# Gate, up and down products of ten row tiles issued as two halves in consecutive steps of a score loop

## The chip, the cores and the metric

One core of one Trainium2 chip. The metric is device time in microseconds (us), median of the runs. Engines: TensorE (PE), its weight loads (PEld), VectorE (DVE), ScalarE (ACT), GpSimd (POOL), and the DMA queue of SyncE (SP).

## The reference

An input `x` of 2048 rows by 128 goes through an attention-like layer and a quantised feed-forward layer, each added to its input and normalised:

```python
x_proj = silu(x @ W1 + b1); u, v, q, k = split(x_proj, 4)
scores = q k^T per head (16 heads of 8)            # 2048 x 2048 for each head
attn = silu(scores) / S                            # no softmax
y = layernorm((attn v) * u, gamma, beta) @ W2 + b2
x = layernorm(x + y)
gate, up = fp4_linear(x, w_gate), fp4_linear(x, w_up)      # 128 -> 352
x = layernorm(x + fp4_linear(silu(gate) * up, w_down))     # 352 -> 128
```

`fp4_linear` quantises its activations and weights in blocks of 16 to the values of a four-bit float.

## The kernel before

The program is written by hand for each engine, with semaphores between them. Its middle is one loop of 256 **steps** (`STEPS`, line 68), the same on TensorE and ScalarE. The query rows are cut into chunks (`WIDTHS`, line 26): six wide ones of 256 rows, then four narrow ones of 128. A wide chunk takes 32 steps, a narrow one 16 (`BEGIN` holds the step with which each begins: 0, 32, 64 and so on to 192, then 208, 224, 240). In step `at`, TensorE issues

- `scores(at)` (line 452): two groups n = 2·at and 2·at+1 of bf16 matmuls. Each fills two PSUM banks of 512 columns. There are three such pairs (`SB`), so group n first waits until ScalarE has finished group n-3 (`attn_ready`);
- `times_v(at-2)` (line 471): eight fp32 matmuls, attention times v, of the step two back (`LAG`), into bank 6 or 7, alternating from chunk to chunk;
- then, if the table `JOB_AT` has one, `job(at)` (line 503): a piece of the other work, put into whichever of banks 6 and 7 is spare.

ScalarE applies silu to each score group, 128x1024 (line 672, through the helper on line 611). A job whose result ScalarE takes (in the loop over tiles that is the gate alone) it takes in the step after the job's, between the two score groups of that step (line 673).

The rest of the network is done for row tiles of 128 rows. Tiles 0 to 9 (`WIDE` = 10) belong to wide chunks 0 to 4, and each is worked on during the chunk after its own, two tiles a chunk. Six jobs make a tile, at offsets from the chunk's first step: `EVEN` and `ODD`, lines 91 and 92. The job `y` is zu transposed and zu times W2; DVE then makes statistics, POOL the reciprocal root, DVE the quantised x. `xqT` transposes it (DVE copies it out), `gate` and `up` are four strips of 32 rows of output each, one matmul of 352 columns to a strip; DVE multiplies silu(gate) by up and quantises. `hqT` transposes the result in three pieces, and `down` is three accumulating sets of four strips, 128 columns each, added up by DVE and normalised. Tiles 10 to 14 have six jobs in some 12 steps each during the narrow chunks (lines 94 to 97), and tile 15 comes after the loop.

An fp32 matmul of the program stands in the trace as two MATMUL records, so a gate job of four has eight.

Each job has one spare bank, and the next may be in the same bank: `job(at)` begins with `wait_job(k - 1)` (line 488), which waits until the engine that takes the job before has read it: ScalarE for a gate (`job_by_act`), DVE for the others (`job_by_vec`). TensorE issues in order, so what is behind such a wait in its program waits too. `wait_spare` (line 495) makes the first `times_v` of a chunk wait for the last job in its bank. DVE's program follows the same table (line 909): for each step first `take_av` (attention times v of the finished chunk, times u, into `zu`, two steps into the next chunk), then its part of the job. Of a tile's chain, `to_out` (line 834) waits on DVE for `down` and then for POOL.

Of the kernel before, what the change touches and what calls it, by code (L numbers as in the profile page):

```python
# [12 lines left out]
P = 128  # L13
# [26 lines left out]
def build(nc, x, W1, b1, W2, b2, gamma, beta, w_gate, w_up, w_down, out):  # L40
    _, S, D = x.shape
    FF = w_gate.shape[0]
# [15 lines left out]
    FT = [(0, P), (P, P), (2 * P, FF - 2 * P)]  # L58
# [21 lines left out]
    def spare_bank(at):  # L80

        return 13 - AV[STEPS[at - LAG][0]] if at >= LAG else 7
# [6 lines left out]
    TAIL = KT - 1  # L89
    WIDE, DENSE = KT - 6, KT - 2  # L90
    EVEN = {"y": 3, "xqT": 7, "gate": 9, "up": 11, "hqT": 15, "down": 17}
    ODD = {"y": 18, "xqT": 22, "gate": 24, "up": 26, "hqT": 30, "down": 31}
    TILE_AT = {t: (BEGIN[t // 2 + 1], ODD if t % 2 else EVEN) for t in range(WIDE)}
    for t in range(WIDE, DENSE):
        TILE_AT[t] = (BEGIN[WIDE // 2 + 1] + LAG + 12 * (t - WIDE),
# [2 lines left out]
    JOB_AT = {at: (kind, i, None) for at, (kind, i) in PREP_AT.items()}  # L98
    for t, (base, offsets) in TILE_AT.items():
        JOB_AT |= {base + d: (kind, 0, t) for kind, d in offsets.items()}  # L100
    JOBS = [JOB_AT[at] for at in sorted(JOB_AT)]
    JOB_BANK = [spare_bank(at) for at in sorted(JOB_AT)]
    job_no = {job: k for k, job in enumerate(JOBS)}
    ACT_JOBS = [k for k, (kind, i, tile) in enumerate(JOBS)
                if kind in ("k", "q", "v", "u") or (kind == "gate" and tile is not None)]
    VEC_JOBS = [k for k in range(len(JOBS)) if k not in ACT_JOBS]

# [8 lines left out]
    with ExitStack() as ctx:  # L116
        def sb(name, shape, dt=F32):
            return ctx.enter_context(nc.sbuf_tensor(name, shape, dt))

        def sem(name):  # L120
            return ctx.enter_context(nc.semaphore(name))
# [26 lines left out]
        w2_centred = sb("w2_centred", [D, D])  # L148
# [4 lines left out]
        wgate_t = sb("wgate_t", [D, FF])  # L153
        wup_t = sb("wup_t", [D, FF])
        wdown_t = sb("wdown_t", [P, 3, D])
# [26 lines left out]
        xqT = sb("xqT", [D, 2, P])  # L182


        TAIL_SMALL, TAIL_GATE, TAIL_UP = (6, 7), (0, 4), (1, 5)
# [21 lines left out]
        tail_y, tail_xqT, tail_xqT_copied = sem("tail_y"), sem("tail_xqT"), sem("tail_xqT_copied")  # L207
        tail_gate, tail_silu, tail_up = sem("tail_gate"), sem("tail_silu"), sem("tail_up")
        tail_hqT, tail_hqT_copied, tail_down = sem("tail_hqT"), sem("tail_hqT_copied"), sem("tail_down")
# [170 lines left out]
        def _(pe):  # L380
            def mm(to, lhsT, rhs, start=True, stop=True):
                return pe.matmul(to, lhsT, rhs, start=start, stop=stop, skip_group_check=True)  # L382

            def columns(n, strips):

                step = 32 if strips else n
                return [slice(a, min(a + step, n)) for a in range(0, n, step)]

            def mm_rows(bank, a, lhsT, rhs, n, m=P, strips=True, **kw):
                for rows in columns(m, strips):  # L390
                    last = mm(ps[rows, bank, a:a + n], lhsT[:, rows], rhs, **kw)
                return last
# [5 lines left out]
            def turn_in_strips(bank, a, src):  # L398
                return mm_rows(bank, a, src, ident[:, :], P)
# [19 lines left out]
            for i, row in enumerate((b1u_row[0:1, 0:D], b1_permuted_row[0:1, 0:D], b1_permuted_row[0:1, D:2 * D])):  # L419
                last = mm(ps[:, 6, i:i + 1], row, ones_row[0:1, 0:1])  # L420
            last.then_inc(b1_made, 1)
            before = {}
            for n, (kind, start, w, bank) in enumerate(HEAD):
# [3 lines left out]
                if kind == "xT":  # L427
                    pe.wait_ge(x_loaded[X_LOADS.index((start, w))], 16)
                    for i in range(w // P):
                        last = pe.transpose(ps[:, bank, i * P:(i + 1) * P], x_sb[:, start // P + i, :], ident[:, :])  # L430
                else:
                    pe.wait_ge(head_act, max(k for k, job in enumerate(HEAD)
                                             if job[0] == "xT" and job[1] < start + w) + 1)
                    if kind == "v":
# [3 lines left out]
                        last = project_v(bank, 0, strips=False)  # L438
                    else:
                        pe.wait_ge(w1_qk_ready, 1 if kind == "k" else 2)  # L440
                        last = project(bank, kind, start, w, strips=False)
# [29 lines left out]
            def times_v(at):  # L471
                c, g, i = STEPS[at]
                w = WIDTHS[c]
                pe.wait_ge(attn_ready, 2 * (at + 1))
                if c == g == 0 and i % TPC == 0:
                    pe.wait_ge(v_padded, i // TPC + 1)
                if g == i == 0:
                    wait_spare(AV[c], at + LAG)
                for k, m in enumerate(ms(c, g)):
                    for a in range(2):  # L480
                        for half in range(2):
                            cols = slice(32 * (2 * half + a), 32 * (2 * half + a) + 32)
                            last = mm(ps[cols, AV[c], 0:w], v_pad[:, i, m, cols],
                                      attn[:, at % RING, a, half, k * w:(k + 1) * w],
                                      start=(m == M_ORDER[0] and i == 0), stop=(m == M_ORDER[-1] and i == KT - 1))
                last.then_inc(av_done, 1)
# [13 lines left out]
                else:  # L500
                    pe.wait_ge(head_act, head_last[bank] + 1)

            def job(at):
                kind, i, tile = JOB_AT[at]
                k = job_no[(kind, i, tile)]
                bank = JOB_BANK[k]
                if k:
                    wait_job(k - 1)
                else:
                    pe.wait_ge(head_act, head_last[bank] + 1)  # L510
                if at >= BEGIN[1] + LAG:

                    pe.wait_ge(av_taken, STEPS[at - LAG][0])
                if tile is not None:
                    last = behind(kind, tile, bank)
                elif kind == "u":
                    last = project(bank, kind, i * CH, CH)
                elif kind in ("q", "k"):
                    last = project(bank, *UNITS[unit_no[(kind, i)]])
                elif kind == "v":  # L520
                    last = project_v(bank, i)
                elif kind == "w2":
                    pe.wait_ge(consts_ready, 1)
                    pe.wait_ge(w2_ready, 1)
                    mm_rows(bank, 0, mean_mat, w2_gamma[:, :], D)
                    mm_rows(bank, D, beta_mat, w2_sb[:, :], D, stop=False)
                    last = mm_rows(bank, D, ones_row, b2_row[:, :], D, start=False)
                elif kind == "down":
                    pe.wait_ge(wq_ready, 3)
                    for t, (f0, fn) in enumerate(FT):  # L530
                        last = turn(bank, t * P, wdown_n[:, f0:f0 + fn], P, fn)
                else:
                    pe.wait_ge(wq_ready, 1 if kind == "gate" else 2)
                    src = wgate_n if kind == "gate" else wup_n
                    for t, (f0, fn) in enumerate(FT):
                        last = turn(bank, f0, src[0:fn, t, :], fn)
                last.then_inc(job_made, 1)

            def y_of(tile, small, off):

                c = chunk_of(tile)
                z = zu[:, tile * P - Q0[c]:(tile + 1) * P - Q0[c]]
                turn_in_strips(small, off, z)
                return mm_rows(small, off + P, z, w2_centred[:, :], P)

            def hqT_of(r, bank):
                for t, (f0, fn) in enumerate(FT):
                    last = turn(bank, t * P, r.xn[:, f0:f0 + fn], P, fn)
                return last

            def down_of(r, small, off):
                for t, (f0, fn) in enumerate(FT):
                    last = mm_rows(small, off, r.hqT[0:fn, t, :], wdown_t[0:fn, t, :], D, start=(t == 0), stop=(t == 2))
                return last

            def behind(kind, tile, bank):
                r = ROWS[tile % 2]
                if kind == "y":
                    return y_of(tile, bank, 0)
                if kind == "xqT":  # L560
                    pe.wait_ge(xq_ready, tile + 1)
                    return turn_in_strips(bank, 0, r.xn[:, 0:D])
                if kind == "gate":
                    return mm_rows(bank, 0, xqT[:, tile % 2, :], wgate_t[:, :], FF)
                if kind == "up":
                    return mm_rows(bank, 0, xqT[:, tile % 2, :], wup_t[:, :], FF)
                if kind == "hqT":
                    pe.wait_ge(hq_ready, tile + 1)
                    return hqT_of(r, bank)
                return down_of(r, bank, 0)  # L570

            for at in range(len(STEPS)):
                scores(at)
                if at >= LAG:
                    times_v(at - LAG)
                if at in JOB_AT:
                    job(at)
            for at in range(len(STEPS) - LAG, len(STEPS)):
# [6 lines left out]
            keep_warm("y")  # L585
            pe.wait_ge(av_taken, len(WIDTHS))
            for i in range(KT - TAIL):
                y_of(TAIL + i, TAIL_SMALL[i], 0).then_inc(tail_y, 1)
            keep_warm("xqT")
            for i, r in enumerate(TAIL_ROWS):  # L590
                pe.wait_ge(xq_ready, TAIL + i + 1)
# [11 lines left out]
            keep_warm("down")  # L603
            for i, r in enumerate(TAIL_ROWS):
                pe.wait_ge(tail_hqT_copied, i + 1)
                down_of(r, TAIL_SMALL[i], 0).then_inc(tail_down, 1)

        @block.scalar
        def _(act):
# [359 lines left out]
```

## Time and profile before

| | us |
|---|---|
| median of 3 runs | 527.5 (527.36 to 527.96) |
| profiled execution | 526.95 |
| its span, first to last instruction | 524.9 |
| PE busy | 502.4 (96%) |
| ACT busy | 491.4 (94%) |
| DVE busy | 210.9 (40%) |
| POOL busy | 63.2 (12%) |

The span is the profiler's, from the first instruction to the last; the time of an execution has some 2 us around it. Matmuls are pipelined and their records overlap, as do ScalarE's: the start of a record is its dispatch, and the rate of an engine is read from the ends of its records.

### The profile page before, as it was taken

How to read it: one execution, taken by the hardware profiler on the slowest of the kernel's cores; microseconds unless marked ns; L12 is line 12 of the kernel's file. 1: busy time of each engine (PE TensorE's matmuls, PEld its weight loads, DVE VectorE, ACT ScalarE, POOL GpSimd, SP SyncE). 2: the span in 40 equal slices, each digit the busy share in tenths (PEclk: the TensorE clock that was granted, in tenths of full speed). 3: DMA queues.
4: the chain of work that ended last, by engine and by line, in shares of the span. 5: the costliest groups of instructions: out<-in, count | busy, mean ns of one | idle time of the engine just before them, and what ended most of it. 6: DMA issues, size and time to landing. Idle time of an engine off the chain costs nothing.

```text
span 524.9 us, 20049 instructions
## 1 busy us (share of the span) xinstructions
PE 502.4 (96%) x9056; PEld 265.2 (51%) x9056; DVE 210.9 (40%) x621; ACT 491.4 (94%) x558; POOL 63.2 (12%) x152
## 2 busy tenths in 40 slices
PE   7799999999999999999999999999999999999996
PEld 4453344444443444444443444444477777777753
DVE  4655552243433332243433332333343354544344
ACT  3899999999999999999999999999999999999920
POOL 6950000001010100101010100101010110101010
PEclk9999999999999999999999999999999999999999
DMA  4881240000000000000000000000000000000000
GB/s 125 229 186 33 62 121 2 1 3 6 2 7 2 7 2 8 1 2 7 2 8 1 7 1 7 1 3 8 1 9 4 9 9 3 10 2 9 4 7 6
DMA packets 13583, 12.12 MB, mean 23 GB/s; under 512 B 1589, under 2 KB 12858, under 8 KB 13498
## 3 DMA queue, kind: packets, MB, share of 16 engines
q1 hardware_dynamic: 12650, 9.05, 6.8%
q0 software_dynamic: 704, 1.66, 1.3%
q8 instruction: 71, 1.16, 0.9%
q10 hardware_dynamic: 144, 0.13, 0.1%
q14 instruction: 14, 0.11, 0.1%
HBM read 1.92 MB, written 1.05 MB: 6 GB/s over the span
## 4 chain that ended last, share of the span: by engine, by line
ACT 49%; PE 33%; issue 12%; DVE 3%; DMA 1%; POOL 1%; SPq 0%; POOLq 0%; DVEq 0%; ACTq 0%
ACT attn L611 48%; PE ps L382 31%; PE ps L396 2%; PE ps L430 1%; DMA k_stack<-parts 1%; POOL rstd_b L370 1%; DMA xn_b<-in_L_attn_b 0%; ACT feat L611 0%; DVE stats_b L780 0%; DVE parts L717 0%; POOL ve_b L369 0%; DVE mv_b L782 0%; DVE x_b L785 0%; ACT v_sb L611 0%; DVE magic_b L860 0%
## 5 line engine op out<-in xcount | busy, mean ns | idle before, releaser
L611 ACT ACTIVATE attn<-ps 128x1024 f32<-128x1024 f32 x512 | 478.4, 1195 | 3.5 <-PE ps L382 3.2
L382 PE MATMUL ps<-attn,v_pad 128*32 128x256 f32 (+1 forms) x5120 | 274.5, 341 | 0.4 <-DVE wdown_t L905 0.3
L382 PE MATMUL ps<-q_stack,k_stack 64*128 64x256 bf16 (+1 forms) x2560 | 173.7, 251 | 10.7 <-ACT attn L611 1.2
L382 PEld LDWEIGHTS ps<-attn,v_pad 128*32 128x32 f32 x5120 | 132.4, 109 | 80.2 <-issue 39.6
L382 PEld LDWEIGHTS ps<-q_stack,k_stack 64*128 64x128 bf16 x2560 | 78.4, 94 | 134.8 <-ACT attn L611 89.0
L369 POOL TENSOR_TENSOR ve_a<-mv_a,eps_col 128x1 f32<-128x1 f32 x24 | 4.5, 189 | 268.3 <-DVE mv_a L782 268.3
L830 DVE TENSOR_TENSOR gate_a<-gate_a,ps 128x352 f32<-128x352 f32 x8 | 4.2, 521 | 55.6 <-PE ps L382 55.6
L369 POOL TENSOR_TENSOR ve_b<-mv_b,eps_col 128x1 f32<-128x1 f32 x24 | 4.6, 190 | 175.6 <-DVE mv_b L782 175.6
L830 DVE TENSOR_TENSOR gate_b<-gate_b,ps 128x352 f32<-128x352 f32 x7 | 3.6, 521 | 47.0 <-PE ps L382 47.0
L382 PE MATMUL ps<-zeros 128*128 128x512 bf16 x63 | 15.7, 399 | 1.2 <-DVE zeros L851 1.2
L717 DVE CAST parts<-feat 128x512 bf16<-128x512 f32 (+1 forms) x10 | 6.8, 683 | 23.9 <-ACT feat L611 23.9
L370 POOL TENSOR_TENSOR rstd_a<-ve_a,minus_half 128x1 f32<-128x1 f32 x24 | 13.2, 549 | 1.9
L370 POOL TENSOR_TENSOR rstd_b<-ve_b,minus_half 128x1 f32<-128x1 f32 x24 | 13.2, 548 | 1.9
L382 PE MATMUL ps<-wgate_t,xqT 128*32 128x352 f32 (+1 forms) x122 | 12.5, 460 | 0.0
L382 PE MATMUL ps<-wup_t,xqT 128*32 128x352 f32 (+1 forms) x122 | 12.4, 459 | 0.0
L785 DVE TENSOR_SCALAR x_b<-x1p_b,mv_b,rstd_b 128x128 f32<-128x128 f32 x16 | 5.5, 346 | 14.9 <-POOL rstd_b L370 14.9
L785 DVE TENSOR_SCALAR x_a<-x1p_a,mv_a,rstd_a 128x128 f32<-128x128 f32 x16 | 5.5, 346 | 14.9 <-POOL rstd_a L370 14.9
L838 DVE COPY hqT_a<-ps 128x256 f32<-128x256 f32 x8 | 3.4, 425 | 19.2 <-PE ps L396 19.2
L844 DVE TENSOR_TENSOR x1p_a<-ps,x_a 128x128 f32<-128x128 f32 x8 | 2.3, 292 | 21.2 <-PE ps L382 21.2
L382 PE MATMUL ps<-xT,w_qk 128*32 128x512 f32 (+3 forms) x56 | 10.3, 553 | 0.5 <-ACT xT L642 0.5
L382 PEld LDWEIGHTS ps<-zeros 128*128 128x128 bf16 x63 | 6.1, 102 | 8.4 <-issue 1.4
L780 DVE BATCH_NORM_STATS2 stats_a<-ps 128x6 f32<-128x128 f32 x8 | 2.4, 298 | 19.1 <-PE ps L382 19.1
(153 smaller groups left out, 346.5 us busy)
## 6 DMA issues: line engine op xcount, KB each, us to landing
k_stack<-parts SPq DMA_DIRECT2D x18, 128.0 KB, 4.3
q_stack<-parts SPq DMA_DIRECT2D x18, 128.0 KB, 2.4
q_stack<-uT SPq DMA_DIRECT2D x2, 448.0 KB, 7.4
x_sb<-in_L_attn_x SPq DMA_DIRECT2D x3, 256.0 KB, 3.6
k_stack<-parts SPq DMA_DIRECT2D x10, 64.0 KB, 3.3
k_stack<-uT POOLq DMA_DIRECT2D x2, 320.0 KB, 4.6
q_stack<-parts SPq DMA_DIRECT2D x8, 64.0 KB, 2.0
out<-x_a SPq DMA_DIRECT2D x8, 64.0 KB, 1.6
```

Source lines behind the costliest of these rows:

```text
L369: link(pool.tensor_tensor(r.ve[:, :], r.mv[:, which, 1:2], eps_col[:, :], ALU.add))
L370: pool.tensor_tensor(r.rstd[:, which:which + 1], r.ve[:, :], minus_half[:, :], ALU.pow).then_inc(rstd_ready, 1)
L382: return pe.matmul(to, lhsT, rhs, start=start, stop=stop, skip_group_check=True)
L396: return pe.transpose(ps[0:m, bank, a:a + n], src[:, 0:m], ident[0:n, 0:n])
L430: last = pe.transpose(ps[:, bank, i * P:(i + 1) * P], x_sb[:, start // P + i, :], ident[:, :])
L611: return act.activation(to, frm, ACT.Silu, **kw)
L717: dve.tensor_copy(p[:, 0, :], f).then_inc(split_done, 1)
L780: dve.bn_stats(r.stats[:, :], src)
L785: return dve.tensor_scalar(to, src, r.mv[:, which, 0:1], r.rstd[:, which:which + 1], ALU.subtract, ALU.mult)
L830: dve.tensor_tensor(r.gate[:, :], r.gate[:, :], ps[:, bank, 0:FF], ALU.mult).then_inc(job_by_vec, 1)
L838: dve.tensor_copy(r.hqT[:, 0:2, :].rearrange("p t n -> p (t n)"), ps[:, bank, 0:2 * P])
L844: dve.tensor_tensor(r.x1p[:, :], ps[:, bank, 0:D], r.x1[:, :], ALU.add).then_inc(job_by_vec, 1)
```

## The change

The gate, up and down jobs of tiles 0 to 9 are issued in two parts: the first in the step before the job's own, the second in its own step. A gate or up is cut into columns 0 to 175 and 176 to 351; a down into its first set of four strips, and the other two. The waits that stood in front of the job (`wait_job(k - 1)` and that on `av_taken`) now stand in front of the first part; there is none between the parts. `job_made` is counted after the second. The down of the odd tiles moves from offset 31 to offset 32, which is the first step of the next chunk, so that its first half is at 31. The jobs of tiles 10 to 14 stay in one step each, but their gate and up are issued as two sets of four matmuls of 176 columns. The y, xqT and hqT jobs are as they were, and the step in which ScalarE takes a gate is too.

```diff
-    ODD = {"y": 18, "xqT": 22, "gate": 24, "up": 26, "hqT": 30, "down": 31}
+    ODD = {"y": 18, "xqT": 22, "gate": 24, "up": 26, "hqT": 30, "down": 32}
...
+    FIRST_AT = {at - 1: at for at, (kind, i, tile) in JOB_AT.items()
+                if tile is not None and tile < WIDE and kind in ("gate", "up", "down")}
...
+            def wait_bank(at, k, bank):
+
                 if k:
                     wait_job(k - 1)
                 else:
...
                 if at >= BEGIN[1] + LAG:
 
                     pe.wait_ge(av_taken, STEPS[at - LAG][0])
-                if tile is not None:
-                    last = behind(kind, tile, bank)
+
+            def first_half(at):
+
+                kind, i, tile = JOB_AT[at]
+                k = job_no[(kind, i, tile)]
+                wait_bank(at - 1, k, JOB_BANK[k])
+                behind(kind, tile, JOB_BANK[k], 0)
+
+            def job(at):
...
+                if at not in FIRST_AT.values():
+                    wait_bank(at, k, bank)
+                if tile is not None and at in FIRST_AT.values():
+                    last = behind(kind, tile, bank, 1)
+                elif tile is not None:
+                    if kind in ("y", "gate", "up", "down"):
+                        behind(kind, tile, bank, 0)
+                    last = behind(kind, tile, bank, 1)
...
-                    return mm_rows(bank, 0, xqT[:, tile % 2, :], wgate_t[:, :], FF)
+                    return mm_rows(bank, some.start, xqT[:, tile % 2, :], wgate_t[:, some], FF // 2)
...
-                return down_of(r, bank, 0)
+                return down_part(r, bank, (1, 2) if second else (0,))
 
             for at in range(len(STEPS)):
                 scores(at)
                 if at >= LAG:
                     times_v(at - LAG)
+                if at in FIRST_AT:
+                    first_half(FIRST_AT[at])
                 if at in JOB_AT:
                     job(at)
```

On TensorE, between the xqT and hqT jobs of a tile of a wide chunk (here the first odd one), before. Rows with `q_stack,k_stack` are a step's scores, those with `attn,v_pad` its times_v:

```order
L382 MATMUL ps<-q_stack,k_stack 128x256 x8
L382 MATMUL ps<-attn,v_pad 32x256 x8
L382 MATMUL ps<-q_stack,k_stack 128x256 x8
L382 MATMUL ps<-attn,v_pad 32x256 x8
L382 MATMUL ps<-wgate_t,xqT 32x352 x4
L382 MATMUL ps<-q_stack,k_stack 128x256 x8
L382 MATMUL ps<-attn,v_pad 32x256 x8
L382 MATMUL ps<-q_stack,k_stack 128x256 x8
L382 MATMUL ps<-attn,v_pad 32x256 x8
L382 MATMUL ps<-wup_t,xqT 32x352 x4
L382 MATMUL ps<-q_stack,k_stack 128x256 x8
```

And the same place in the change:

```order
L387 MATMUL ps<-q_stack,k_stack 128x256 x8
L387 MATMUL ps<-attn,v_pad 32x256 x8
L387 MATMUL ps<-wgate_t,xqT 32x176 x4
L387 MATMUL ps<-q_stack,k_stack 128x256 x8
L387 MATMUL ps<-attn,v_pad 32x256 x8
L387 MATMUL ps<-wgate_t,xqT 32x176 x4
L387 MATMUL ps<-q_stack,k_stack 128x256 x8
L387 MATMUL ps<-attn,v_pad 32x256 x8
L387 MATMUL ps<-wup_t,xqT 32x176 x4
L387 MATMUL ps<-q_stack,k_stack 128x256 x8
L387 MATMUL ps<-attn,v_pad 32x256 x8
L387 MATMUL ps<-wup_t,xqT 32x176 x4
```

The step without a job between gate and up is gone: the first half of up stands in the step right behind the second half of gate, and in front of the scores of the step after.

On TensorE at the end of a wide chunk, before: the last two pieces of the hqT of the odd tile, its down in the chunk's last step, and the first steps of the next chunk:

```order
L396 MATMUL ps<-ident,xn_b 128x128 x2
L396 MATMUL ps<-ident,xn_b 96x128
L382 MATMUL ps<-q_stack,k_stack 128x256 x8
L382 MATMUL ps<-attn,v_pad 32x256 x8
L382 MATMUL ps<-wdown_t,hqT_b 32x128 x12
L382 MATMUL ps<-q_stack,k_stack 128x256 x8
L382 MATMUL ps<-attn,v_pad 32x256 x8
```

And in the change:

```order
L401 MATMUL ps<-ident,xn_b 128x128 x2
L401 MATMUL ps<-ident,xn_b 96x128
L387 MATMUL ps<-q_stack,k_stack 128x256 x8
L387 MATMUL ps<-attn,v_pad 32x256 x8
L387 MATMUL ps<-wdown_t,hqT_b 32x128 x4
L387 MATMUL ps<-q_stack,k_stack 128x256 x8
L387 MATMUL ps<-attn,v_pad 32x256 x8
L387 MATMUL ps<-wdown_t,hqT_b 32x128 x8
L387 MATMUL ps<-q_stack,k_stack 128x256 x8
```

Two thirds of down have moved behind the scores of the next chunk's first step, and so has all that DVE and POOL do with it.

## Rows read from the trace of the kernel before

**Rows 1.** The page, its part 1: busy time, share of the span and instructions.

```profile
PE 502.4 (96%) x9056; PEld 265.2 (51%) x9056; DVE 210.9 (40%) x621; ACT 491.4 (94%) x558; POOL 63.2 (12%) x152
```

**Rows 2.** ScalarE by stretches: us, ACT busy, PE clock, DMA share, GB/s.

```profile
143.17:202.57 59.40, 59.40 (x68) 1.00 0.02 4
...
380.76:501.00 120.24, 118.74 (x134) 1.00 0.03 6
```

**Rows 3.** Timeline, even tile, gate and up: start, us, engine, operation [idle before].

```profile
156.46 0.40 PE L382 MATMUL ps<-ident,xn_a 128*32 128x128 f32 x8
156.79 0.68 PE L382 MATMUL ps<-q_stack,k_stack 64*128 64x256 bf16 x8
...
160.12 0.78 PE L382 MATMUL ps<-wgate_t,xqT 128*32 128x352 f32 x8
160.83 0.61 PE L382 MATMUL ps<-q_stack,k_stack 64*128 64x256 bf16 x8
161.37 1.07 PE L382 MATMUL ps<-attn,v_pad 128*32 128x256 f32 x16
162.38 0.61 PE L382 MATMUL ps<-q_stack,k_stack 64*128 64x256 bf16 x8
162.92 1.07 PE L382 MATMUL ps<-attn,v_pad 128*32 128x256 f32 x16
163.80 0.78 PE L382 MATMUL ps<-wup_t,xqT 128*32 128x352 f32 x8
```

**Rows 4.** Timeline of ScalarE alone around the silu of that gate.

```profile
161.27 1.26 ACT L611 ACTIVATE attn<-ps 128x1024 f32<-128x1024 f32 x1
162.19 0.70 ACT L611 ACTIVATE gate_a<-ps 128x352 f32<-128x352 f32 x1
162.53 3.10 ACT L611 ACTIVATE attn<-ps 128x1024 f32<-128x1024 f32 x3
```

**Rows 5.** Timeline, odd tile: ScalarE's silu of the gate, and TensorE's steps there.

```profile
189.23 1.07 PE L382 MATMUL ps<-attn,v_pad 128*32 128x256 f32 x16
190.10 0.65 ACT L611 ACTIVATE gate_b<-ps 128x352 f32<-128x352 f32 x1
...
190.44 2.13 ACT L611 ACTIVATE attn<-ps 128x1024 f32<-128x1024 f32 x2
```

**Rows 6.** Timeline, a job behind ScalarE's silu of the job before (line 490).

```profile
19.23 0.70 ACT L611 ACTIVATE feat<-ps,b_col 128x512 f32<-128x512 f32 x1
...
19.98 0.27 PEld L382 LDWEIGHTS ps<-w_sb,xT 128*32 128x32 f32 x12 [2.04 <-ACT feat L611]
```

**Rows 7.** Timeline, a job behind DVE's quantised x: one wait more.

```profile
184.13 0.29 DVE L762 TENSOR_TENSOR xn_b<-xn_b,scale_b 128x128 f32<-128x128 f32 x1
184.54 0.19 PEld L382 LDWEIGHTS ps<-ident,xn_b 128*32 128x32 f32 x8 [0.53 <-issue]
184.57 0.43 PE L382 MATMUL ps<-ident,xn_b 128*32 128x128 f32 x8
```

**Rows 8.** Timeline at the end of a wide chunk, where scores come late.

```profile
202.13 0.33 PEld L382 LDWEIGHTS ps<-q_stack,k_stack 64*128 64x128 bf16 x8 [0.20 <-issue]
```

**Rows 9.** ScalarE alone in one-row windows, at the same place.

```profile
200.38 2.28 ACT L611 ACTIVATE attn<-ps 128x1024 f32<-128x1024 f32 x2
201.29 2.31 ACT L611 ACTIVATE attn<-ps 128x1024 f32<-128x1024 f32 x2
```

**Rows 10.** The tile attn, 143 to 261 us: durations min, median, max.

```profile
L611 ACT ACTIVATE attn<-ps x129: 1018/1218/1405, 141.9 to 260.7; 128x1024 f32<-128x1024 f32 x129
```

**Rows 11.** Timeline from the last down behind a wide chunk to the y of tile 10.

```profile
380.45 0.29 DVE L844 TENSOR_TENSOR x1p_b<-ps,x_b 128x128 f32<-128x128 f32 x1 [1.61 <-PE ps L382]
...
382.26 0.34 DVE L785 TENSOR_SCALAR x_b<-x1p_b,mv_b,rstd_b 128x128 f32<-128x128 f32 x1 [0.93 <-POOL rstd_b L370]
383.56 0.42 DVE L776 SCALAR_TENSOR_TENSOR zu<-ps,uT 128x256 f32<-128x256 f32 x1 [0.96 <-PE ps L382]
...
384.89 0.40 PE L382 MATMUL ps<-ident,zu 128*32 128x128 f32 x8
```

More of the change, by code:

```diff
@@ L100, in build @@
         JOB_AT |= {base + d: (kind, 0, t) for kind, d in offsets.items()}
+    FIRST_AT = {at - 1: at for at, (kind, i, tile) in JOB_AT.items()
+                if tile is not None and tile < WIDE and kind in ("gate", "up", "down")}
+    assert not FIRST_AT.keys() & JOB_AT.keys()
+    assert all(spare_bank(at - 1) == spare_bank(at) for at in FIRST_AT.values())
     JOBS = [JOB_AT[at] for at in sorted(JOB_AT)]
@@ L501, in wait_spare @@
                     pe.wait_ge(head_act, head_last[bank] + 1)
[L503 to L506, printed above, removed]
+            def wait_bank(at, k, bank):
                 if k:
@@ L513, in job @@
                     pe.wait_ge(av_taken, STEPS[at - LAG][0])
-                if tile is not None:
-                    last = behind(kind, tile, bank)
+            def first_half(at):
[4 more added lines that the diff above has]
+            def job(at):
+                kind, i, tile = JOB_AT[at]
+                k = job_no[(kind, i, tile)]
+                bank = JOB_BANK[k]
+                if at not in FIRST_AT.values():
[6 more added lines that the diff above has]
+                    last = behind(kind, tile, bank, 1)
                 elif kind == "u":
@@ L537, in job, with y_half, y_of @@
                 last.then_inc(job_made, 1)
-            def y_of(tile, small, off):
+            def y_half(tile, bank, second):
                 c = chunk_of(tile)
                 z = zu[:, tile * P - Q0[c]:(tile + 1) * P - Q0[c]]
-                turn_in_strips(small, off, z)
-                return mm_rows(small, off + P, z, w2_centred[:, :], P)
+                if second:
+                    return mm_rows(bank, P, z, w2_centred[:, :], P)
+                return turn_in_strips(bank, 0, z)
+            def y_of(tile, bank):
+                y_half(tile, bank, 0)
+                return y_half(tile, bank, 1)
             def hqT_of(r, bank):
@@ L549, in hqT_of, with down_part, behind @@
                 return last
-            def down_of(r, small, off):
-                for t, (f0, fn) in enumerate(FT):
-                    last = mm_rows(small, off, r.hqT[0:fn, t, :], wdown_t[0:fn, t, :], D, start=(t == 0), stop=(t == 2))
+            def down_part(r, bank, ts):
+                for t in ts:
+                    fn = FT[t][1]
+                    last = mm_rows(bank, 0, r.hqT[0:fn, t, :], wdown_t[0:fn, t, :], D, start=(t == 0), stop=(t == 2))
                 return last
-            def behind(kind, tile, bank):
+            def behind(kind, tile, bank, second):
                 r = ROWS[tile % 2]
+                some = slice(FF // 2 * second, FF // 2 * (second + 1))
                 if kind == "y":
-                    return y_of(tile, bank, 0)
+                    return y_half(tile, bank, second)
                 if kind == "xqT":
@@ L563, in behind @@
                 if kind == "gate":
-                    return mm_rows(bank, 0, xqT[:, tile % 2, :], wgate_t[:, :], FF)
+                    return mm_rows(bank, some.start, xqT[:, tile % 2, :], wgate_t[:, some], FF // 2)
                 if kind == "up":
-                    return mm_rows(bank, 0, xqT[:, tile % 2, :], wup_t[:, :], FF)
+                    return mm_rows(bank, some.start, xqT[:, tile % 2, :], wup_t[:, some], FF // 2)
                 if kind == "hqT":
@@ L587, in _ @@
             for i in range(KT - TAIL):
-                y_of(TAIL + i, TAIL_SMALL[i], 0).then_inc(tail_y, 1)
+                y_of(TAIL + i, TAIL_SMALL[i]).then_inc(tail_y, 1)
             keep_warm("xqT")
@@ L605, in _ @@
                 pe.wait_ge(tail_hqT_copied, i + 1)
-                down_of(r, TAIL_SMALL[i], 0).then_inc(tail_down, 1)
+                down_part(r, TAIL_SMALL[i], (0, 1, 2)).then_inc(tail_down, 1)
         @block.scalar
```

## The prediction

> **What bounds the kernel now.** I read the page first: TensorE is busy for 96% of the span and ScalarE for 94% [rows 1]. That does not say which one sets the pace, and an average over the span can't. So the second view is ScalarE cut into stretches, one for each wide chunk. Between 143.17 and 202.57 us it is busy for all of 59.40 us [rows 2], and the other chunks of this kind read alike. Five of them (steps 32 to 191) carry the ten tiles whose jobs the change cuts. A busy engine can still be fed late, so the third view is its pace. Starts of its records run ahead of the work, so ends count. In [rows 4] three score groups end at 162.53 + 3.10 = 165.63 and the gate before them at 162.19 + 0.70 = 162.89: 2.74 us, 0.915 each. The gate itself takes from the end of the group before (161.27 + 1.26 = 162.53) to 162.89, or 0.36. Sixty-four groups at 0.917 and two gates at 0.36 make 59.4, which is the whole chunk. **ScalarE bounds the wide chunks, without a gap**: however TensorE's jobs are spread, there is almost nothing to win there.
>
> TensorE on the other hand has room. A step without a job takes it 162.38 - 160.83 = 1.55 us [rows 3] against ScalarE's 1.83. A gate or up adds 0.6 and makes that step late, but groups are made up to three ahead, and the steps behind make it good.
>
> How late may a score group be? [Rows 8, 9] show the one place in a wide chunk where it is just too late: the down of the odd tile pushes the scores of the next chunk's first step to 202.13. Their first silu is the second of the two in the lower of [rows 9], so it ends at 201.29 + 2.31 = 203.60. The silu before it ends at 200.38 + 2.28 = 202.66, so at pace it would have ended at 203.58. So a group ends no sooner than 203.60 - 202.13 = 1.47 us after its matmuls start. This includes the shortest duration of such a silu, 1.02 [rows 10]; I take 0.44 + 1.02 = 1.46. The loss there is about 0.02 a chunk.
>
> **The change, part by part.**
>
> *Halving the gate and up.* The eight records of a 352-column job take 160.83 - 160.12 = 0.71 us until the next scores start, and those of the 128-column xqT 156.79 - 156.46 = 0.33 [rows 3]. A job is two rounds of four strips, so that is 0.38 for 2 x 224 columns, 0.85 ns a column, and about 0.12 for changing to the scores. A half therefore takes 0.30 + 0.12 = 0.42. Two halves cost 0.84 in place of 0.71, but TensorE has 0.28 to spare a step: nothing. The added waits on already met semaphores: nothing, for the same reason. In the jobs of tiles 10 to 14 both halves stand together, so the change to scores is paid once: nothing, though ScalarE is idle there for 1.5 of 120.24 us [rows 2]; these gaps stay.
>
> *The first half of up, one step earlier.* This is the term that counts. It needs the spare bank, so it waits for ScalarE's silu of the gate. ScalarE takes the gate in the step after the gate's own, which is now the very step that holds the first half of up. Call the end of that silu T (162.89 in [rows 4]). In that step TensorE starts times_v at 161.37 [rows 3], and would start the half 163.80 - 162.92 = 0.88 later, at 162.25. T is 0.6 us after that, and the second half of gate, shorter by 0.29, makes TensorE arrive earlier still. So TensorE waits some 0.9 us, and behind the wait are the scores of the next step, which before started at 162.38. In the odd tile T is 190.10 + 0.65 = 190.75, and times_v starts at 189.23 [rows 5]: the same.
>
> What is late then, by T:
> - T to the first weight load: 0.05. A wait of this kind stands in [rows 6]: the silu ends at 19.93, the load starts at 19.98. The upper bound is [rows 7], 184.42 to 184.54 = 0.12, where a second wait comes in between. I take 0.05, since this one is the same wait.
> - Weight load to matmul: 0.03 [rows 7]. Half of up until the scores start: 0.42.
> - Scores until the end of their silu: 1.46.
>
> That is T + 1.96. At pace it ends two groups after T: 1.83 (162.89 to 165.63 less one group; 190.75 to 192.57 in the odd tile). **The stall is 0.13 us for each tile, 1.3 for ten.** The next step's scores start 0.54 + 0.88 + 0.42 = 1.84 later and leave at most 0.01 more; after it TensorE gains 0.28 a step and is level again before hqT. The bounds: with the wait at 0.12 in place of 0.05 it is 0.20 a tile; with a half at exactly 0.71 / 2 = 0.36 it is 0.07.
>
> At this place a rule of the Trainium skill gives another figure. The trace has 1.02 us as the shortest silu of 1024 columns [rows 10]. ScalarE: Activation LUTs, Rules for kernel authors, budgets about 0.3 us for an ACTIVATE and about 0.83 ns an element. That makes an estimate of 1.15 us, and by it the stall would be 0.26 a tile, 2.6 in all. The trace has the duration itself, so the sum goes by that.
>
> *The first half of gate, one step earlier.* It waits for DVE's copy of xqT, one step after xqT instead of two. hqT and down of the odd tile already stand so, and scores and times_v, 1.5 us, lie between. Nothing. *The first half of down* waits for DVE's two copies of hqT in the same way: nothing.
>
> *The last two thirds of down after the chunk's end.* The scores that were late at 202.13 come 0.4 earlier. The 0.02 are saved, five times: -0.1. On DVE, down's addition moves by at most one step of TensorE, 1.55 us, from 380.45 to 382.0 in the last such chunk, where the distance to the next y is shortest. Its chain to the end of the normalisation lasts 382.60 - 380.45 = 2.15, so `take_av` starts at 384.15 in place of 383.56 and ends at 384.57. The y of tile 10 is at 384.89 [rows 11]: 0.3 of cover is left. If it were gone, y would be late by some tenths in a step where TensorE has as much to spare.
>
> **The sum**: 1.3 - 0.1 = +1.2 us. The profiled execution's 526.95 becomes 528.15. It lay 0.55 under the median, so the median goes from 527.5 to **528.7**. A measurement of this kernel can tell about 0.2% (1.05 us) from no change, so the forecast is only just on the slow side of that.
>
> **Rivals.**
>
> *A, the wait is covered, no change.* If ScalarE's shortest path is 0.13 shorter than I add up (the half nearer 0.36, the signal faster), only the 0.1 at the chunk's ends is left, or a stall under 0.1 a tile. For it: each of my four pieces is read at another place, and the margin is a few per cent of them. Against: they were read where the same engines do the same thing. Time: 527.4 to 528.5. It decides where T to scores is under 0.37 us.
>
> *B, faster.* The smoother load lets TensorE never fall behind, and the stalls go that TensorE's long jobs cause. For it: halves put at most 0.30 + 0.12 in one step, and the tightest place behind even tiles (down, then y) gains 0.1. Against: [rows 2] show one loss in a wide chunk, and it is worth 0.02. The point from which it decides is a gap of over 0.2 a chunk, and there is none. Time: 527.4 at best unless the narrow chunks' 1.5 us shrink too (526.4), whose jobs stay in place.
>
> *C, the wait is dearer.* The wait on `job_by_act` takes 0.12 as in [rows 7] or more, or an idle TensorE starts more slowly: 0.20 to 0.26 a tile, 529.4 to 530. For it: TensorE is empty when T comes. Against: [rows 6] is that case too and took 0.05.
>
> **How the numbers follow.** The forecast's own range is 528.5 to 529.2 (0.11 to 0.18 a tile), chance 0.45. A has 0.35, and C 0.12, B 0.08. The 0.2% line at 528.55 lies at the edge of A, so slower gets the forecast and C, 0.57; of B only a third is a gain of more than 0.2%, 0.03; the rest, 0.40, is within 0.2%. The range that leaves out 2 in 10 goes from inside A to inside C: 527.5 to 529.6.
>
> **What would show it.** In the changed kernel's waits TensorE should stand behind ScalarE's gate in the step after each gate of tiles 0 to 9, for about 0.9 us, ten times. The silu of the score group two after each gate should start anew, with a duration of 1.02 instead of 1.28, and each wide chunk should be 59.6 us. The late scores at the chunk's ends should be gone. I am wrong if chunks stay at 59.4, if TensorE doesn't wait there, or if the time outside the wide chunks moves by more than 0.2 us.

## The result, and the profile after

| | kernel before | changed kernel |
|---|---|---|
| median of 20 runs each | 528.0 us | 529.79 us |
| ratio, with its 95% interval | | 1.0027 (1.0016 to 1.0038) |
| profiled execution | 526.95 | 529.22 |
| its span | 524.9 | 527.2 |

The ratio is 1.4 us of slow-down, between 0.85 and 2.0; the two medians are 1.8 us apart, which lies in that interval. The forecast was +1.2. As a plain time the forecast missed: 529.79 is above its own 528.5 to 529.2 and above the wide range of 527.5 to 529.6. Half a microsecond of the miss is in its starting point: it was made from a median of three runs of the kernel before, 527.5, and over 20 runs that kernel's median is 528.0. The ratio is what compares the two kernels, and 527.5 with 1.4 on top is 528.9.

**The chunks.** ScalarE by stretches in the changed kernel, as [rows 2]. Each begins with the first score group of a wide chunk:

```profile
144.35:203.97 59.62, 59.60 (x67) 1.00 0.02 4
203.97:263.60 59.63, 59.62 (x67) 1.00 0.02 5
```

A wide chunk has grown from 59.40 to 59.62 us. By the ends of the records, before rounding, it is 0.228 each and 1.14 for five. ScalarE is still shown as busy for nearly all of it, because its records overlap. A gap of this size shows in ends alone.

**One tile.** The timeline of the changed kernel where [rows 3] and [rows 4] are in the one before:

```profile
161.42 0.48 PE L387 MATMUL ps<-wgate_t,xqT 128*32 128x176 f32 x8
...
162.38 1.07 PE L387 MATMUL ps<-attn,v_pad 128*32 128x256 f32 x16
163.34 0.83 ACT L641 ACTIVATE gate_a<-ps 128x352 f32<-128x352 f32 x1
...
164.22 0.16 PEld L387 LDWEIGHTS ps<-wup_t,xqT 128*32 128x32 f32 x8 [1.26 <-ACT gate_a L641]
164.23 0.51 PE L387 MATMUL ps<-wup_t,xqT 128*32 128x176 f32 x8 [0.78 <-ACT gate_a L641]
164.66 0.33 PEld L387 LDWEIGHTS ps<-q_stack,k_stack 64*128 64x128 bf16 x8 [0.28 <-issue]
...
165.21 1.07 PE L387 MATMUL ps<-attn,v_pad 128*32 128x256 f32 x16
```

And ScalarE alone in a window of one or two rows:

```profile
163.34 0.83 ACT L641 ACTIVATE gate_a<-ps 128x352 f32<-128x352 f32 x1
163.69 2.44 ACT L641 ACTIVATE attn<-ps 128x1024 f32<-128x1024 f32 x2
```

Read it in order of time. TensorE has issued its times_v by 163.26 (162.38 + 0.88) and stands until the silu of the gate ends at 163.34 + 0.83 = 164.17. The first weight load follows at 164.22, the scores at 164.66, and the second of the two silus behind the gate ends at 163.69 + 2.44 = 166.13. That is 1.96 us after the gate by the rounded rows and 1.95 before rounding, where 1.83 is ScalarE's pace (1.834 in the kernel before). So 0.115 us are lost at these first scores. The second scores behind the wait are late by a little more: with T for the end of the gate's silu, the fourth group after it ends at T + 3.79 in all ten tiles, against T + 3.67 before. **The stall is 0.12 us a tile.** Ten of them, less 0.016 saved at the end of each of five chunks, are the 1.14. The odd tile reads the same:

```profile
191.42 0.73 ACT L641 ACTIVATE gate_b<-ps 128x352 f32<-128x352 f32 x1
...
192.20 0.16 PEld L387 LDWEIGHTS ps<-wup_t,xqT 128*32 128x32 f32 x8 [1.15 <-ACT gate_b L641]
```

The waits of the changed kernel, weight loads only (us in total, times, longest), have a new releaser, ten times:

```profile
PEld ps L387 <- ACT gate_a L641: 6.3, 5, 1.3
PEld ps L387 <- ACT gate_b L641: 5.8, 5, 1.2
```

These 12.1 us are how long the weight path was empty in front of ten halves. TensorE would have stood for most of that time elsewhere: its waits for ScalarE to free the banks of a score group have shrunk, first the kernel before, then the changed one:

```profile
PEld ps L382 <- ACT attn L611: 90.1, 246, 0.8
PEld ps L387 <- ACT attn L641: 63.4, 193, 0.8
```

ScalarE loses 1.2 us by it.

**Why the span grew by 2.3.** Step 32, where the first of the five chunks begins, comes 1.06 us later than before (84.71 against 83.65), in code that the change does not touch. The five chunks add 1.14. From there to the end the two kernels differ by 0.04 us: 120.45 and 120.49 for the rest of the loop, and 22.69 behind it in both. All engines by ten-microsecond stretches: the length, busy time and count of PE, PEld, DVE, ACT and POOL, then TensorE's granted clock, DMA share and GB/s. First the kernel before, then the changed one:

```profile
10.00:20.00 10.00, 7.62 (x52) 4.28 (x50) 7.37 (x15) 7.42 (x12) 8.97 (x14) 1.00 0.71 191
20.00:30.00 10.00, 9.27 (x178) 4.92 (x180) 5.38 (x7) 8.52 (x11) 9.19 (x15) 1.00 0.90 225
```

```profile
10.00:20.00 10.00, 7.31 (x49) 4.18 (x47) 7.86 (x14) 7.01 (x12) 8.96 (x14) 1.00 0.75 193
20.00:30.00 10.00, 9.42 (x144) 4.63 (x148) 4.34 (x6) 8.24 (x11) 9.44 (x15) 0.83 0.82 208
```

The granted clock was 0.83 between 20 and 30 us in this execution: for a third of the stretch it was at 1.2 GHz in place of 2.4. TensorE had been busy for 7.31 of the ten us before. The start differs from run to run (below), so spans of single executions don't measure the change. The chunks do.

### The profile page after: what moved, and what is told of

Same layout as the page of the kernel before. It is cut to its first block, busy times and chain, and to the rows that moved or that the text cites. A ratio compares the mean times of both kernels' runs of the same rounds, so it can differ in the third digit from the quotient of the medians.

```text
span 527.2 us, 20527 instructions
## 1 busy us (share of the span) xinstructions
PE 500.3 (95%) x9294; PEld 275.7 (52%) x9296; DVE 210.4 (40%) x621; ACT 492.8 (93%) x558; POOL 63.8 (12%) x152
## 4 chain that ended last, share of the span: by engine, by line
PE 40%; ACT 40%; issue 14%; DVE 3%; DMA 1%; POOL 1%; SPq 0%; POOLq 0%; DVEq 0%; ACTq 0%
ACT attn L641 38%; PE ps L387 38%; PE ps L401 1%; DMA k_stack<-parts 1%; PE ps L435 1%; POOL rstd_b L375 1%; ACT gate_b L641 0%; DMA xn_b<-in_L_attn_b 0%; ACT feat L641 0%; ACT gate_a L641 0%; DVE parts L747 0%; DVE stats_b L810 0%; POOL ve_b L374 0%; DVE mv_b L812 0%; DVE x_b L815 0%
## 5 line engine op out<-in xcount | busy, mean ns | idle before, releaser
L387 PE MATMUL ps<-q_stack,k_stack 64*128 64x256 bf16 (+1 forms) x2560 | 169.1, 251 | 7.8 <-DMA q_stack<-parts 1.3
L387 PEld LDWEIGHTS ps<-q_stack,k_stack 64*128 64x128 bf16 x2560 | 81.6, 94 | 110.6 <-ACT attn L641 58.7
L387 PE MATMUL ps<-wup_t,xqT 128*32 128x176 f32 (+1 forms) x242 | 14.5, 318 | 7.2 <-ACT gate_a L641 3.9
L387 PE MATMUL ps<-wgate_t,xqT 128*32 128x176 f32 (+1 forms) x242 | 14.4, 314 | 0.2 <-ACT xqT L708 0.2
L387 PEld LDWEIGHTS ps<-wup_t,xqT 128*32 128x32 f32 (+1 forms) x242 | 7.0, 110 | 14.2 <-ACT gate_a L641 6.3
L387 PEld LDWEIGHTS ps<-wgate_t,xqT 128*32 128x32 f32 (+1 forms) x242 | 8.0, 111 | 4.1 <-ACT xqT L708 0.4
```

## Experiments

Each was run beside the kernel before: 8 to 12 executions of each version (4 of act_late) against 26 or 31 of that kernel. "Chunk" is the wide chunk of steps 64 to 95, from the first dispatch of one to that of the next, as in [rows 2].

| run | ratio (95% interval) | chunk, us |
|---|---|---|
| kernel before | 1 | 59.40 |
| the change | 1.0027 (1.0016 to 1.0038) | 59.62 |
| act_early | 0.9994 (0.9983 to 1.0005) | 59.38 |
| act_late | 1.0187 (1.0169 to 1.0205) | 61.45 |
| up_only | 1.0025 (1.0015 to 1.0035) | 59.64 |
| up_whole | 0.9993 (0.9980 to 1.0007) | 59.38 |
| up_first64 | 1.0017 (1.0004 to 1.0030) | 59.63 |
| up_first288 | 1.0052 (1.0035 to 1.0070) | 59.98 |
| y14_later | 0.9976 (0.9961 to 0.9990) | 59.40 |
| y14_act_early | 0.9977 (0.9962 to 0.9991) | 59.38 |

### act_early: the silu of the gate sooner, TensorE's program unchanged

```diff
-                    if a == 0 and at - 1 in JOB_AT:
+                    if a == 0 and at - 1 in JOB_AT and at - 1 not in FIRST_AT.values():
                         job(at - 1)
+                    if a == 1 and at in FIRST_AT.values():
+                        job(at)
```

> The change, but ScalarE takes the gate of tiles 0 to 9 at the end of the gate's own step, one score group sooner; TensorE's program is that of the change. Theory W (all of the cost is TensorE's wait for the silu of the gate in front of the first half of up): the silu ends 0.92 us sooner, TensorE comes to the half after that, no wait, wide chunks of 59.38 us, total about 0.1 us under the kernel before. Rival H (the cost is in TensorE's longer program: twice the matmuls in gate and up, more changes between jobs and scores, more waits): TensorE's program is unchanged, so 59.6 us a chunk and +1.2 us remain.

The timeline of this kernel, at the even tile of the chunk of steps 64 to 95:

```profile
161.10 0.94 ACT L641 ACTIVATE gate_a<-ps 128x352 f32<-128x352 f32 x1
161.16 1.07 PE L387 MATMUL ps<-attn,v_pad 128*32 128x256 f32 x16
...
162.09 0.16 PEld L387 LDWEIGHTS ps<-wup_t,xqT 128*32 128x32 f32 x8 [0.34 <-ACT gate_a L641]
```

The silu ends at 162.04, and TensorE reaches the half just then: by its own pace it would start it at 161.16 + 0.88 = 162.04, and it starts it at 162.09. The chunk is 59.38 us, and its expected figure was 59.38. The whole cost of the change is gone from the chunks, and the ratio has 1 in its interval, with every instruction that it added to TensorE still there. Rival H falls.

### act_late: the silu one score group later

```diff
-                    if a == 0 and at - 1 in JOB_AT:
+                    if a == 0 and at - 1 in JOB_AT and at - 1 not in FIRST_AT.values():
                         job(at - 1)
+                    if a == 1 and at - 1 in FIRST_AT.values():
+                        job(at - 1)
```

> The change, but ScalarE takes the gate of tiles 0 to 9 one score group later than the change does; TensorE's program is that of the change. Theory W: the silu ends T + 0.92, but only one group in place of two is then left until the late one is due, so the stall is 0.13 + 0.92 = 1.04 us a tile, wide chunks of 61.5 us, +10.3 us over the kernel before. Rival H: no dependence on the place of the silu, +1.2 us.

ScalarE alone in short windows of this kernel:

```profile
165.17 0.84 ACT L641 ACTIVATE gate_a<-ps 128x352 f32<-128x352 f32 x1
166.94 1.02 ACT L641 ACTIVATE attn<-ps 128x1024 f32<-128x1024 f32 x1 [0.92 <-PE ps L387]
```

The silu ends at 166.01 and the next score group, which is the late one here, at 166.94 + 1.02 = 167.96, where 166.93 was due: 1.03 us. The chunk is 61.45, 2.05 more than before, and the ratio is 1.7 to 2.1%, or 8.9 to 10.8 us, against 10.3 expected. The silu comes 0.92 us later and costs 0.92 us more, one for one.

### up_only and up_whole: the parts of the change apart

up_only, from the change:

```diff
-    ODD = {"y": 18, "xqT": 22, "gate": 24, "up": 26, "hqT": 30, "down": 32}
+    ODD = {"y": 18, "xqT": 22, "gate": 24, "up": 26, "hqT": 30, "down": 31}
-                if tile is not None and tile < WIDE and kind in ("gate", "up", "down")}
+                if tile is not None and tile < WIDE and kind in ("up",)}
```

> The kernel before with only the up jobs of tiles 0 to 9 in two halves over two steps; gate and down are whole, the odd down is back at offset 31. Theory W: the whole cost is here, 0.13 us a tile, +1.3 us over the kernel before, and the 0.02 us at the ends of the chunks are still lost. Rival H, or a rival D (the later down of the odd tile delays DVE): at most a third of the cost, +0.4 us, or none.

up_whole, from the change:

```diff
-                if tile is not None and tile < WIDE and kind in ("gate", "up", "down")}
+                if tile is not None and tile < WIDE and kind in ("gate", "down")}
```

> The change with up whole again in its own step; gate and down of tiles 0 to 9 in halves, the odd down at offset 32. Theory W: no wait for the silu of the gate, wide chunks of 59.38 us, 0.1 us under the kernel before. Rival H: two thirds of +1.2 us remain, +0.8 us. Rival D: all of it remains.

ScalarE by stretches, the chunk of steps 64 to 95 of up_only and then that of up_whole:

```profile
145.04:204.68 59.64, 59.62 (x68) 1.00 0.02 4
```

```profile
143.57:202.95 59.38, 59.38 (x68) 1.00 0.02 4
```

Up alone has the whole cost, and the 0.02 us above the change's 59.62 are those at the end of the chunk. Gate and down in halves, with the odd down in the next chunk, cost nothing and give 0.02 a chunk. Rival D falls as well. The ratio of up_whole, 0.9993, has 1 in its interval: the gain of 0.1 us is seen in the chunks and not in the times.

### up_first64 and up_first288: another place for the cut

```diff
                 some = slice(FF // 2 * second, FF // 2 * (second + 1))
+                if kind == "up" and tile < WIDE:
+                    some = slice(64, FF) if second else slice(0, 64)
...
-                    return mm_rows(bank, some.start, xqT[:, tile % 2, :], wup_t[:, some], FF // 2)
+                    return mm_rows(bank, some.start, xqT[:, tile % 2, :], wup_t[:, some], some.stop - some.start)
```

> The change, with the up of tiles 0 to 9 cut after column 64 in place of 176. Theory W with both scores counted: the first part is 0.19 us shorter, so the scores of the next step are no longer late (T + 1.76 against T + 1.83), but the second part is 0.19 longer, and the scores behind it end at T + 3.79 where T + 3.67 is due: the same stall of 0.12 us, one step later, wide chunks of 59.62 us, +1.2 us over the kernel before. Rival F (only the part in front of the first scores counts, so a small first part is free): 59.38 us a chunk, no cost.

The timeline of up_first64 from the first part of up:

```profile
164.84 0.32 PE L387 MATMUL ps<-wup_t,xqT 128*32 128x64 f32 x8 [0.78 <-ACT gate_a L643]
165.09 0.61 PE L387 MATMUL ps<-q_stack,k_stack 64*128 64x256 bf16 x8
165.63 1.07 PE L387 MATMUL ps<-attn,v_pad 128*32 128x256 f32 x16
166.51 0.67 PE L387 MATMUL ps<-wup_t,xqT 128*32 128x288 f32 x8
167.11 0.61 PE L387 MATMUL ps<-q_stack,k_stack 64*128 64x256 bf16 x8
```

ScalarE alone, the two silus that end with that of the last scores shown:

```profile
166.44 2.13 ACT L643 ACTIVATE attn<-ps 128x1024 f32<-128x1024 f32 x2
```

For up_first288 the same two slices are cut at 288:

> The change, with the up of tiles 0 to 9 cut after column 288 in place of 176. Theory W: 112 columns more in two rounds are 0.19 us more between the silu of the gate and the scores of the next step, which end at T + 2.13 where T + 1.83 is due: 0.30 us a tile, wide chunks of 59.98 us, +2.9 us over the kernel before. Rival (the cost is that of stopping and starting TensorE, whatever is behind the wait): 59.62 us a chunk, +1.2 us.

With 288 in place of 64, the first part and the scores behind it:

```profile
163.65 0.69 PE L387 MATMUL ps<-wup_t,xqT 128*32 128x288 f32 x8 [0.78 <-ACT gate_a L643]
164.28 0.61 PE L387 MATMUL ps<-q_stack,k_stack 64*128 64x256 bf16 x8
164.71 1.02 ACT L643 ACTIVATE attn<-ps 128x1024 f32<-128x1024 f32 x1 [0.20 <-PE ps L387]
```

The first scores start 0.25 us after the start of a first part of 64 columns, 0.43 after one of 176, and 0.63 after one of 288. The large part costs what was expected, 59.98 a chunk. The small one saves nothing: its first scores are in time, but those of the following step start at 167.11, and their silu ends at 166.44 + 2.13 = 168.57. The gate ended 0.06 before 164.84, at 164.78; four groups later, at 164.78 + 3.67 = 168.45, that silu was due. So 0.12 us are lost, one step later. In the change itself the second scores are just as late, T + 3.79. So an earlier cut does not help: from the wait on, up, the first scores and a times_v have to be done before the second scores, and their sum doesn't change. The ratio, 1.0004 to 1.0030, leaves out only that the small part is free; the 0.12 are from the trace.

### y14_later and y14_act_early: where a gap really is

In [rows 2] ScalarE has 1.5 us of gaps in the narrow chunks. The kernel before at the largest of them:

```profile
474.42 0.29 DVE L844 TENSOR_TENSOR x1p_b<-ps,x_b 128x128 f32<-128x128 f32 x1 [1.63 <-PE ps L382]
...
476.49 0.28 DVE L776 SCALAR_TENSOR_TENSOR zu<-ps,uT 128x128 f32<-128x128 f32 x1
...
476.92 0.43 PE L382 MATMUL ps<-ident,zu 128*32 128x128 f32 x8 [0.98 <-DVE zu L776]
...
477.93 1.02 ACT L611 ACTIVATE attn<-ps 128x1024 f32<-128x1024 f32 x1 [1.28 <-PE ps L382]
```

ScalarE is idle for 1.28 us in front of this group, which ends 1.38 us later than at its pace. DVE has the down of tile 13 and its normalisation ahead of the zu of tile 14, TensorE waits for zu with the scores behind, and ScalarE runs empty. y14_later is the kernel before with one line changed (tile 14's y and xqT a step later):

```diff
-    TILE_AT[DENSE] = (BEGIN[-2] + LAG, {"y": 0, "xqT": 4, "gate": 6, "up": 8, "hqT": 12, "down": 13})
+    TILE_AT[DENSE] = (BEGIN[-2] + LAG, {"y": 1, "xqT": 5, "gate": 6, "up": 8, "hqT": 12, "down": 13})
```

> The kernel before with the y of tile 14 one step later (and its xqT too, one step before its gate, as in the other narrow tiles). In the narrow chunks ScalarE has a gap of 1.38 us in step 243: the scores are behind the y of tile 14, which waits for DVE's zu, which is behind the down of tile 13. Theory: one step later zu is there, the gap goes and none takes its place, narrow part 120.0 us in place of 121.4, 1.4 us under the kernel before. Rival: the chain of tile 14 is a step shorter between y and down, its xqT waits for DVE instead, and the gap moves there: no gain.

The timeline of y14_later:

```profile
478.58 0.62 PE L382 MATMUL ps<-q_stack,k_stack 64*128 64x128 bf16 x16
...
479.20 0.28 DVE L776 SCALAR_TENSOR_TENSOR zu<-ps,uT 128x128 f32<-128x128 f32 x1
...
480.03 0.40 PE L382 MATMUL ps<-ident,zu 128*32 128x128 f32 x8
```

and ScalarE by stretches, from the first dispatch of the narrow chunks to the end of the last score group, first the kernel before, then y14_later:

```profile
380.76:502.23 121.47, 119.97 (x134) 1.00 0.03 6
383.50:503.56 120.06, 119.86 (x134) 1.00 0.03 7
```

The zu is there half a microsecond before it is needed, ScalarE's gaps are 0.2 us in place of 1.5, and the stretch is 1.41 us shorter. The ratio is 0.9976, a gain of 1.3 us (0.5 to 2.1) where 1.4 was expected. This version beats both kernels.

y14_act_early has the changes of act_early and of y14_later on top of the halves.

> The change with ScalarE taking the gates of tiles 0 to 9 at the end of their own step, and the y and xqT of tile 14 one step later. If both act alone: wide chunks 59.38 us, narrow part 120.0 us, 1.5 us under the kernel before. Against the kernel before with the later y alone, at most 0.1 us, since ScalarE has nothing left to give in the wide chunks.

It is 0.9977, no different from y14_later alone: in the wide chunks there is nothing left to take.

## Why the prediction was right

- *ScalarE bounds the wide chunks without a gap.* Right. In three versions with TensorE's work spread in other ways and no late scores (act_early, up_whole, y14_act_early), the chunk is 59.38, 0.02 under the kernel before, and no less.
- *The first half of up waits for the silu of the gate.* Right, ten times. The predicted empty time of TensorE was 0.9 us; it is 164.23 - 163.26 = 0.97.
- *T + 1.96, a stall of 0.13.* Right to 0.01: it was T + 1.95, a stall of 0.115 at the first scores and 0.12 with the second. Before rounding, the pieces are wait to weight load 0.051 (predicted 0.05), load to matmul 0.002 (0.03), half of up until the scores 0.438 (0.42), scores to the end of their silu 1.458 (1.46). The second and third were off by 0.03 and 0.02, in opposite directions, and nearly cancel. For a stall of 0.12 that is partly luck, and the prediction gave its own range a chance of 0.45 only. The wait with 0.12 (rival C) did not come. Of the two rows that priced it, the one with the same kind of wait in front, [rows 6], was the one to take.
- *By the Trainium skill's budget* for an ACTIVATE (ScalarE: Activation LUTs, Rules for kernel authors) the stall would have been 0.26. Here the silu behind the wait took 1.02 us (the row at 166.94 in act_late), not 1.15, and the measurement decides. The prediction also left out the condition that the page sets: its 0.3 us are for an activation whose bias is read from a tensor, and the silu of the scores has none. The kernel before has both kinds at 512 columns, 0.69 with such a bias and 0.60 without:

```profile
12.86 0.69 ACT L611 ACTIVATE feat<-ps,b_col 128x512 f32<-128x512 f32 x1 [1.04 <-PE ps L382]
...
14.63 0.60 ACT L611 ACTIVATE v_sb<-ps 128x512 f32<-128x512 f32 x1 [0.32 <-PE ps L382]
```

- *The halves, the first half of gate, the halves of down: nothing.* Shown by up_whole for gate and down. For the halves as such it is shown by act_early.
- *At most 0.01 more from the second scores.* Right in size. What the prediction did not say is that the two are nearly tied, so that making the first scores punctual gains nothing. The run with 64 columns brought this out.
- *Minus 0.1 at the chunks' ends.* Right: 59.38 against 59.40, and up_only against the change.
- *zu has 0.3 us of cover before the y of tile 10.* In the changed kernel's timeline it is 387.09 - 386.72 = 0.37:

```profile
386.30 0.42 DVE L806 SCALAR_TENSOR_TENSOR zu<-ps,uT 128x256 f32<-128x256 f32 x1
...
387.09 0.40 PE L387 MATMUL ps<-ident,zu 128*32 128x128 f32 x8
```

- *"I am wrong if the time outside the wide chunks moves by more than 0.2 us."* In the profiled execution it moved by 1.1 us, and the sign as it was written came true. All but 0.04 of it lies before step 32, where the program is the same; the sign did not allow for a start that differs between executions of the same code.
- *Rival A* (covered) and *rival B* (faster) needed a shorter path or a gap in ScalarE, and there is neither. B looked at the right loss in the wrong place. A load spread more evenly gives nothing where the bound engine has no gap, and the one large gap, 1.28 us in ScalarE's row at 477.93, was in a chunk that the change did not touch. I had read it as part of "these gaps stay" and did not look who made it.

What stays open: the times alone hold the slow-down between 0.85 and 2.0 us. The 1.14 are from one trace of each kernel, and nothing shows that the start adds none of the remaining 0.3.

## What to carry to other kernels

When work is moved a step earlier on an engine with time to spare, ask what its wait is for and when that comes. Issue is in order, so the spare time is lost in front of the wait, and what stands behind it belongs to the engine that sets the pace. A job that is cut in two takes its first wait to the first half. The consumer of the buffer then has to move as well; here one place in ScalarE's order makes the change free, though still no faster. And before load is levelled on one engine, look for gaps in the ends of the bound engine's records: where there are none, nothing can be won there.

## What the runs showed of the hardware

The start of the program, up to step 32, was not the same in all profiled executions of unchanged code. Step 32 began at 83.65 us in the kernel before and at 86.39 in y14_later; from there to step 192 the two programs are the same and take equally long. In the latter the clock was below full speed between 10 and 20 us:

```profile
10.00:20.00 10.00, 7.10 (x41) 3.59 (x39) 7.36 (x14) 5.75 (x9) 8.97 (x14) 0.85 0.76 185
```

A clock of 0.85 there, or of 0.83 ten us later in the changed kernel, comes with 1 to 3 us, as much as the change itself or more.

The mean granted clock of whole executions is on record too, for 57 of the kernel before. The 13 at 0.999 or more took 526.67 to 527.62 us, mean 527.26; the 39 at 0.996 or less took 527.75 to 530.57, mean 528.57. So 1.3 us go with the clock, though the program is the same. Sorted so, after the fact, the few executions at 0.999 or more of the other versions lie where the traces put them, against the same kernel before beside them: up_first64 +1.2 us (4 executions), up_first288 +2.9 (3), act_late +10.2 (2), act_early -0.1 (5), up_whole +0.1 (3), y14_later -1.2 (2); y14_act_early, -1.9, has a single one. That the clock is the cause was not tried, and it is not all: the execution of up_whole had full clock up to step 32 and came there at 84.42, 0.8 us later than the kernel before.

Record durations of ScalarE say how far its dispatch ran ahead. In the steady stretches those of a score group are 1.2 to 1.55 us, with ends 0.917 apart all the same, and tell nothing of the work. A duration of 1.02 shows that nothing was dispatched ahead: in the changed kernel the four groups from the late one on have it, and of these the first lost 0.115 us, the third 0.01 and the others nothing.
